# Three head groups' attention values summed into one PSUM bank, in more and shorter pieces, with the side work in other slots

### What is the reference?

```python
q, k, v = proj(wq, bq), proj(wk, bk), proj(wv, bv)      # (B, 16, T, 8)
q, k = _apply_rope(q, cos, sin), _apply_rope(k, cos, sin)
att = softmax(where(causal, q @ k^T / sqrt(8), -1e10))  # (B, 16, T, T)
y = einsum('bhts,bhsd->bhtd', att, v)                   # (B, 16, T, 8)
x = layernorm(x + y.reshape(B, T, C) @ wp.T + bp)
xd, wd = dequantized(mx_fp6(x)), dequantized(mx_fp6(weight))   # blocks of 32
return layernorm(x + xd @ wd.T + bias)
```

### What was edited?

The values of a head now take a 9-row cell (8 values and the sum) in their 32-row quarter. Groups 0, 1 and 2 are laid into three cells side by side and added up in `val_ps` (the other rows of each stationary tile are zeros), so the bank is copied, turned and normalized once for three groups and once for the fourth. The value matmuls of a group are cut into five pieces of 256 columns in five slots, in place of 512, 384 and 128 + 256 columns in three. The tables place the side work in other slots; the second linear product and its residual add move from the next batch's group 0 to the same batch's group 3. The output projection's weight rows are reordered for the new order of the channels.

```diff
-        VALUES_AT = {0: [0], 2: [1], 6: [3, 2]}
+        A, B1, C1, D1, E1 = [(0, 0, 2)], [(0, 2, 4)], [(1, 1, 3)], [(1, 3, 4), (3, 3, 4)], [(2, 2, 4)]
+        VALUES_AT = ({0: A, 1: B1, 4: C1, 5: D1, 6: E1}, {5: A, 6: B1, 7: C1, 8: D1, 9: E1},
+                     {0: A, 1: B1, 4: C1, 5: D1, 6: E1}, {0: A, 1: B1, 2: C1, 3: D1, 4: E1})
...
-        MISC = [((0, 1), "linear"), ((0, 3), "max"), ((0, 5), "q"), ((0, 7), "v"), ((0, 9), "y"),
-                ((1, 1), "y_back"), ((1, 3), "max"), ((1, 5), "project"), ((1, 7), "k"), ((1, 9), "y"),
-                ((2, 4), "max"), ((2, 9), "y"), ((3, 1), "xd_last"), ((3, 3), "max"), ((3, 4), "linear_last"), ((3, 8), "xd"),
-                ((3, 9), "y")]
+        MISC = [((0, 2), "q"), ((0, 3), "max"), ((0, 8), "y"), ((1, 1), "y_back"), ((1, 2), "max"), ((1, 3), "project"),
+                ((1, 4), "k"), ((2, 3), "max"), ((2, 7), "v"), ((3, 1), "xd_last"), ((3, 3), "max"),
+                ((3, 4), "linear_last"), ((3, 5), "xd"), ((3, 6), "y"), ((3, 8), "linear")]
...
+        def value_columns(par, j, g, c):
+
+            first = PAD - CELL * (g % (NG - 1)) + VW * (4 * g + c)
+            return val[par][:, j, first:first + VW]
...
-            def value_part(b, g, j, par):
-
-                n = NG * b + g
-                if j == 0 and not (is_at(b, 0) and g == 0):
-                    pe.wait_ge(y_copied, n)
+            def value_part(b, g, j, lo, hi, par):
+
+                starts = g in (0, NG - 1) and j == 0 and lo == 0
+                if starts and not (is_at(b, 0) and g == 0):
+                    pe.wait_ge(y_copied, 2 * b + y_part(g))
...
-                    last = nc.tensor.matmul(val_ps[32 * c:32 * c + VW, j * P:T],
-                                            val[par][:, j, 4 * g + c, :], pr, start=j == 0, stop=j == 2,
-                                            skip_group_check=True)
+                    last = nc.tensor.matmul(val_ps[32 * c:32 * c + VW, at:at + width],
+                                            value_columns(par, j, g, c), pr, start=starts,
+                                            stop=j == 2 and g in (NG - 2, NG - 1), skip_group_check=True)
...
-            def norm_y(b, g, use):
+            def norm_y(b, y, use):
 
                 use.filled(dve)
-                src = use.ps[:, :].rearrange("p (i c w) -> p i c w", i=NT, w=VW)
-                V.reciprocal(rden[:, :, :], src[:, :, :, D]).then_inc(rden_set, 1)
...
+                to = slice((NG - 1) * y, NG - 1 + y)
+                n = NG - 1 if y == 0 else 1
...
-                        if what == "linear":
-                            add_residual(b - 2, misc_use(b, "linear"), x2, x1_bias, x1b_done)
...
+                        if (g, k) == DVE_AT["add2"] and not first and not last:
+                            add_residual(b - 1, misc_use(b, "linear"), x2, x1_bias, x1b_done)
```

More of the change, by code:

```diff
@@ L59, in build_layer @@
     VW = 32
+    CELL = D + 1
+    PAD = 2 * CELL
     assert C == P and D == 8 and NT == 4 and NG == 4 and B % 2 == 0
@@ L99, in build_layer @@
         ks = [sb(f"ks{i}", [P, 2, NP, T], BF16) for i in range(2)]
-        val = [sb(f"val{i}", [P, NT, H, VW]) for i in range(2)]
+        val = [sb(f"val{i}", [P, NT, PAD + H * VW]) for i in range(2)]
         rowmax = sb("rowmax", [P, 2, 2, 2, 2, 2 * NT, 2])
@@ L110, in build_layer @@
         y_raw = sb("y_raw", [P, 2, T])
-        rden = sb("rden", [P, NT, 4])
-        y_tok = sb("y_tok", [P, NT, H, D])
+        rden = sb("rden", [P, 4 * NT, NG])
+        y_tok = sb("y_tok", [P, 4 * NT, NG, D])
         backT = sb("backT", [P, T])
@@ L265, in stacked_before @@
             return 16 * 4 * f - 16 * 2 * 2
-        MISC = [((0, 1), "linear"), ((0, 3), "max"), ((0, 5), "q"), ((0, 7), "v"), ((0, 9), "y"),
-                ((1, 1), "y_back"), ((1, 3), "max"), ((1, 5), "project"), ((1, 7), "k"), ((1, 9), "y"),
-                ((2, 4), "max"), ((2, 9), "y"), ((3, 1), "xd_last"), ((3, 3), "max"), ((3, 4), "linear_last"), ((3, 8), "xd"),
-                ((3, 9), "y")]
[L275 to L283, removed]
-        POOL_AT = {"bias2_last": (3, 1), "bias1_last": (3, 7), "deviation_last": (3, 6),
[L285 to L288, removed]
@@ L290, in build_layer @@
-        VALUES_AT = {0: [0], 2: [1], 6: [3, 2]}
+        MISC = [((0, 2), "q"), ((0, 3), "max"), ((0, 8), "y"), ((1, 1), "y_back"), ((1, 2), "max"), ((1, 3), "project"),
+                ((1, 4), "k"), ((2, 3), "max"), ((2, 7), "v"), ((3, 1), "xd_last"), ((3, 3), "max"),
+                ((3, 4), "linear_last"), ((3, 5), "xd"), ((3, 6), "y"), ((3, 8), "linear")]
+        ACT_AT = {"xd_last": (3, 2), "half_ulp_last": (2, 2),
+                  "weights": (3, 8), "q_swap": [(0, 2), (0, 3)], "k_swap": [(1, 5), (1, 6)], "y_copy": [(3, 5), (0, 7)],
+                  "y_back": (1, 1), "q_hi": (0, 8), "q_mid": (1, 2), "k_hi": (2, 3), "k_mid": (3, 4),
+                  "xd": (3, 6), "half_ulp": (2, 5), "norm1": [(1, 9), (2, 0), (2, 1), (2, 2)],
+                  "norm2": [(0, 5), (0, 6), (0, 9), (1, 0)]}
@@ new lines, in build_layer @@
+        DVE_AT = {"quantize_last": [(2, 0), (2, 2)], "norm_last": (3, 7),
+                  "weights": [(1, 4), (2, 6), (3, 2)], "y_norm": [(3, 7), (0, 9)],
+                  "stats2": (0, 1), "moments2": (0, 2), "q_cos": (0, 4), "shift2": (0, 5),
+                  "add1": (1, 4), "stats1": (1, 5), "moments1": (1, 6), "k_cos": (2, 1), "shift1": (1, 8),
+                  "block_scales": (2, 3), "binades": (2, 7), "values": (2, 8), "add2": (3, 9)}
+        POOL_AT = {"bias2_last": (3, 1), "bias1_last": (3, 7), "deviation_last": (3, 6),
+                   "deviation2": (0, 3), "q_sin": (0, 4), "q_sum": (0, 6), "bias1": (0, 1), "q_rest": (0, 9), "q_lo": (1, 3),
+                   "deviation1": (1, 6), "k_sin": (1, 7), "k_sum": (2, 1), "over_scales": (2, 4),
+                   "k_rest": (3, 3), "k_lo": (3, 6), "step_down": (2, 6),
+                   "round_add": (2, 8), "round_sub": (2, 8), "dequantize": (3, 0), "bias2": (3, 2)}
@@ L291, in build_layer @@
+        A, B1, C1, D1, E1 = [(0, 0, 2)], [(0, 2, 4)], [(1, 1, 3)], [(1, 3, 4), (3, 3, 4)], [(2, 2, 4)]
+        VALUES_AT = ({0: A, 1: B1, 4: C1, 5: D1, 6: E1}, {5: A, 6: B1, 7: C1, 8: D1, 9: E1},
+                     {0: A, 1: B1, 4: C1, 5: D1, 6: E1}, {0: A, 1: B1, 2: C1, 3: D1, 4: E1})
         FRONT = ["q", "k"]
         LAST = ["xd_last", "linear_last"]
-        BACK = ["y_back", "project", "xd", "linear"]
+        BACK = ["y_back", "project", "xd"]
         def is_at(b, *ns):
@@ L307, in misc_order @@
                     continue
-                if what in FRONT and not has_front(b) or last and (what in ("v", "xd") or what == "max" and g == NG - 1):
+                if what in FRONT and not has_front(b) or last and (what in ("v", "xd", "linear") or what == "max" and g == NG - 1):
                     continue
@@ L311, in misc_order @@
                     continue
-                order.append(((g, k), "weights" if what == "linear" and is_at(b, 1) else what))
+                order.append(((g, k), "weights" if what == "linear" and first else what))
             return order
@@ L373, in max_bank, with cells, y_part @@
             return max_ps[m % 3], m - before
+        def cells(par):
+            return val[par][:, :, PAD:PAD + H * VW].rearrange("p i (h w) -> p i h w", w=VW)
+        def value_columns(par, j, g, c):
+            first = PAD - CELL * (g % (NG - 1)) + VW * (4 * g + c)
+            return val[par][:, j, first:first + VW]
+        def y_part(g):
+            return g // (NG - 1)
         def head(g, c):
@@ L475, in body @@
                     send_max_rows(sp, b, 1, misc_use(b, "max", 0), par)
-                if not is_at(b, 0):
-                    load_residual(sp, b - 1)
                 if not is_at(b, 0, B - 1):
@@ L484, in body @@
                     store(sp, b - 2)
+                load_residual(sp, b)
                 send_max_rows(sp, b, 3, misc_use(b, "max", 2), par)
@@ L492, in _ @@
                 body(b, b % 2)
-            load_residual(sp, B - 1)
             store(sp, B - 2)
@@ L625, in softmax_bank @@
                 last.then_inc(exp_full, 1)
-            def value_part(b, g, j, par):
-                n = NG * b + g
-                if j == 0 and not (is_at(b, 0) and g == 0):
-                    pe.wait_ge(y_copied, n)
-                pe.wait_ge(masked, 5 * n + (2, 4, 5, 4)[j])
+            def value_part(b, g, j, lo, hi, par):
+                starts = g in (0, NG - 1) and j == 0 and lo == 0
+                if starts and not (is_at(b, 0) and g == 0):
+                    pe.wait_ge(y_copied, 2 * b + y_part(g))
+                pe.wait_ge(masked, 5 * (NG * b + g) + (2, 4, 5, 4)[j])
+                at, width = lo * P, (hi - lo) * P
                 for c in range(4):
                     if j == 0:
-                        pr = prob[g % 2][:, c, :]
+                        pr = prob[g % 2][:, c, at:at + width]
                     elif j == 1:
```

(93 more changed lines are left out.)

### What does the profiler show before the change?

How to read it: one execution, slowest core, us unless ns; L and a number is a source line. 1 busy time by engine, 2 the same in 40 slices (tenths; PEclk the granted TensorE clock), 3 DMA queues, 4 the chain that set the end, 5 groups by cost and what they waited for, 6 DMA issues and landing times.

```text
span 392.4 us, 8276 instructions
## 1 busy us (share of the span) xinstructions
PE 358.0 (91%) x2864; PEld 190.8 (49%) x2898; DVE 330.9 (84%) x859; ACT 280.0 (71%) x544; POOL 240.3 (61%) x317
## 2 busy tenths in 40 slices
PE   7889998999999999999999989999999999979753
PEld 2256453464456545554455545654456446534322
DVE  4899999789889898889988988889988998884675
ACT  2677786778768887688758886688767776867421
POOL 6385673275875688376866688467854375544431
PEclk9999999999999999999999999999999999998995
DMA  7355920842065032823075033823065000110100
GB/s 249 106 145 189 167 82 18 187 98 70 14 180 124 3 109 74 182 48 108 4 190 112 1 109 109 164 33 109 1 166 109 28 3 3 29 31 28 28 0 27
DMA packets 27158, 33.69 MB, mean 86 GB/s; under 512 B 3121, under 2 KB 24273, under 8 KB 25745
## 3 DMA queue, kind: packets, MB, share of 16 engines
q1 hardware_dynamic: 26108, 32.25, 32.0%
q10 hardware_dynamic: 1008, 0.92, 0.7%
HBM read 17.96 MB, written 14.68 MB: 83 GB/s over the span
## 4 chain that ended last, share of the span: by engine, by line
PE 53%; DVE 16%; POOL 12%; ACT 8%; issue 5%; DMA 5%; SPq 1%; POOLq 0%; ACTq 0%; DVEq 0%
PE val_ps L642 12%; PE max_ps L601 10%; PE exp_ps L622 9%; DVE rowmax L1106 6%; PE misc L555 5%; PE misc L569 5%; PE max_ps L604 5%; PE misc L562 3%; ACT prob L920 3%; DMA ks<-k_parts 2%; POOL prob L1475 2%; POOL part L520 2%; POOL xq L527 2%; POOL rot_a L510 2%; POOL rot_b L505 2%
## 5 line engine op out<-in xcount | busy, mean ns | idle before, releaser
L1106 DVE TENSOR_REDUCE rowmax<-max_ps 128x1 f32<-128x384 f32 (+2 forms) x448 | 213.5, 528 | 23.1 <-PE max_ps L604 20.5
L920 ACT ACTIVATE prob<-exp_ps 128x512 f32<-128x512 f32 x320 | 185.8, 595 | 64.5 <-PE exp_ps L622 61.7
L1475 POOL TENSOR_SCALAR_AFFINE_SELECT prob<-prob 128x512 f32<-128x512 f32 (+1 forms) x160 | 87.5, 549 | 117.2 <-ACT prob L920 116.5
L622 PE MATMUL exp_ps<-qs,ks 128*128 128x512 bf16 (+2 forms) x509 | 120.8, 301 | 7.1 <-ACT prob L920 5.1
L601 PE MATMUL max_ps<-ks,qs 128*128 128x384 bf16 (+3 forms) x483 | 111.6, 297 | 2.8 <-DVE rowmax L1106 1.5
L642 PE MATMUL val_ps<-prob,val 128*32 128x512 f32 (+1 forms) x992 | 86.7, 445 | 0.5 <-issue 0.5
L604 PE MATMUL max_ps<-causal_bf,ident_bf 128*128 128x256 bf16 (+1 forms) x320 | 80.3, 251 | 3.3 <-POOL prob L1475 1.2
L601 PEld LDWEIGHTS max_ps<-ks,qs 128*128 128x128 bf16 x512 | 44.7, 97 | 78.3 <-issue 41.1
L622 PEld LDWEIGHTS exp_ps<-qs,ks 128*128 128x128 bf16 x512 | 46.5, 98 | 37.4 <-ACT prob L920 19.9
L604 PEld LDWEIGHTS max_ps<-causal_bf,ident_bf 128*128 128x128 bf16 x320 | 31.3, 98 | 11.4
L642 PEld LDWEIGHTS val_ps<-prob,val 128*32 128x32 f32 x992 | 21.6, 109 | 23.1 <-issue 21.0
(11 more groups left out here) (160 smaller groups left out, 386.7 us busy)
## 6 DMA issues: line engine op xcount, KB each, us to landing
qs<-q_parts SPq DMA_DIRECT2D x14, 384.0 KB
ks<-k_parts SPq DMA_DIRECT2D x14, 384.0 KB, 6.4
q_parts<-part SPq DMA_DIRECT2D x8, 384.0 KB, 2.6
k_parts<-part SPq DMA_DIRECT2D x8, 384.0 KB, 2.6
q_parts<-part SPq DMA_DIRECT2D x8, 256.0 KB, 2.9
k_parts<-part SPq DMA_DIRECT2D x8, 256.0 KB, 2.9
x_res<-x SPq DMA_DIRECT2D x8, 256.0 KB, 3.5
xT<-xT SPq DMA_DIRECT2D x7, 256.0 KB, 3.3
```

Source lines behind the costliest of these rows:

```text
L622: last = nc.tensor.matmul(exp_ps[k % 2][:, at:at + T - j * P], ks[par][:, s, p, j * P:(j + 1) * P], qs[par][:, p, j * P:T], start=True, st ...
L920: nc.scalar.activation(prob[g % 2][:, k, :], exp_ps[k % 2][:, :], ACT.Exp, scale=EXP_SCALE).then_inc(exp_done, 1)
L1106: return V.tensor_reduce(to, scores, X, ALU.max)
L1475: G.affine_select(out=at, in_=at, compare_op=ALU.is_ge, fill=0.0, base=0, pattern=pattern, channel_multiplier=-1).then_inc(masked, 1)
```

### How long did it take before?

| | before |
|---|---|
| time, median of 3 (lowest to highest) | 393.55 us (393.16 to 394.17) |
| profiled execution: its time, its span | 394.14 us, 392.4 us |
| TensorE matmul (PE) busy | 358.0 us (91%) |
| VectorE (DVE) busy | 330.9 us (84%) |
| ScalarE (ACT) busy | 280.0 us (71%) |
| GpSimd (POOL) busy | 240.3 us (61%) |
| busy in 190 to 240 us: PE, DVE, ACT, POOL | 48.27, 43.81, 39.01, 36.09 us |
| chain of work that ended last, by engine | PE 53%, DVE 16%, POOL 12%, ACT 8% |
| PE, value matmuls (L642), 992 records | 86.7 us busy |
| PE, transposes of `y_raw` (L555), 124 records | 19.3 us busy |
| ACT, copies of `val_ps` (L926), 31 | 18.3 us busy, 592 ns each |
| PE granted clock, 40 to 340 us | 1.00 |

### What did the forecast say?

The prediction took TensorE's order to bound the middle of the kernel. 7 us saved by turns, 15 us lost to stretches and about 14 us less waiting gave a net gain of about 6 us: 388 us, range 381 to 397 us.

### Faster or slower?

Slower: a run takes 4.8% more time than it did.

The changed kernel takes 412.54 us (411.67 to 414.06) against 393.86 us of the kernel before in the same runs: a ratio of 1.048, 95% interval 1.0458 to 1.0502. It is 18.7 us slower.

A forecast was written before the change was run, and what follows sets the result against it.

The forecast's parts named there:

- 2 us less waiting per batch: TensorE's waits in groups 0, 2 and 3: new tables spread side work, saving about 14 us over seven batches.
- The saving of 7 us by missing turns: On TensorE, 16 of 31 turns of the values go, each holding the engine about 0.43 us: 7 us saved.
- The cost of 15 us for the pieces: On TensorE, two more value stretches for each of 31 groups, each at a fixed 0.24 us: 15 us lost.
- the 8 us net of pieces and turns: TensorE's own work was to grow by some 8 us, from added value stretches against removed turns.
- The strongest counter-case that was named: VectorE's row maxima pace groups 2 and 3, waits shrink under 1 us per batch: 397 us; slower had chance 0.29.

### Why was the prediction wrong?

The prediction said 388 us: 7 us saved by 16 missing turns of the values, 15 us lost by 62 more stretches of value matmuls, and 14 us won back since the new slots would leave 2 us less waiting per batch. The kernel took 412.5 us.

**The main cause of the loss is the new places of the side work, which tie the engines into a longer chain from batch to batch; the shorter value pieces are the second cause.** The first step of GpSimd's split of k now comes last in an unbroken row of rounding, bias and masks. ScalarE has to wait for it (1.25 us) just ahead of the copy of the value bank, whose turn TensorE takes one slot later (it waits 1.33 us), and the load of the next x stands behind the parts of k in SyncE's list and lands only as the next batch's q product, now three slots earlier, wants it. A batch grew from 43.45 to 46.09 us, and seven times that is the loss. With the splits of k alone put back at their former slots the kernel took 406.7 us (5.9 us back); with two more slots between the copies and their turns as well 402.3 us (4.4 us more); with three stretches of values per group as well 397.3 us (5.0 us more). So some 10 of the 18.7 us came back with places in the lists, and 5 with the pieces; 3.4 us did not come back. How much falls to each depends on the order in which they are undone: the pieces alone, put into the kernel before, cost 9.7 us.

**The saving of 7 us by missing turns** was right as work: the turns' busy time halved from 19.3 to 9.8 us. It did not reach the end, since each remaining turn now waited about 1 us (14.5 us in 15 waits).

**The cost of 15 us for the pieces** was right as TensorE's own work: a stretch of 256 columns holds the engine 0.66 us in the changed kernel, 0.23 us beyond its columns, against 0.24 us computed from a stretch of 384. The two pieces of 128 columns that share a slot take no longer than one of 256, so it is the stretch that costs and not the matmul. As time it was worth less: the pieces alone, in the kernel before, cost 9.7 us, and in the changed kernel taking them back gave nothing (412.4 us) until the chain had been opened, and then 5.0 us. The page "TensorEngine Tiling (Array Packing)" of the Trainium skill, section "Key Properties", says that changing the tiling mode drains TensorE; the trace agrees in so far as the single matmul on 32 columns that turns the row maxima also starts 0.31 us after the one before it, where others start after 0.22. The records overlap there all the same (the profile gives the matmul before it 0.38 us), and no run here separates drain from weight load.

**The step that failed is "2 us less waiting per batch".** It took evenly spread busy time for less waiting. The rounding does come earlier (TensorE no longer waits for it, 2.7 us before), but the groups did not become more even in length: groups 0 to 3 lasted 11.5, 11.1, 10.9 and 10.0 us in one batch before, 11.9, 11.9, 9.8 and 12.5 us after, waits included. What was to be read is the distance in slots between each producer and its consumer, engine by engine. The batch grew by 2.64 us; with about 1.1 us of TensorE's own added work (the 8 us net of pieces and turns, over seven to eight batches) that leaves some 1.5 us more waiting where 2 us less was forecast, which over seven batches is 25 us, the whole distance from 388 to 412.5 us. The profiles bear it out: in one batch TensorE had no matmul running for 3.22 us, before for 1.69 us. The table of the kernel before had shown it busy for 48.27 of 50 us, which left little room for 2 us less per batch, even though short waits can hide in overlapping records. The strongest counter-case that was named, a pace set by VectorE's row maxima with the pieces showing in full (397 us), named the wrong engine: VectorE's share of the span fell, and its row maxima waited 50.3 us for TensorE, before 20.5.

**Why single repairs misled.** Slack at the turns alone (two more slots between the copies and them) gave 412.9 us, merged pieces alone 412.4 us: both looked worthless. In the first the turns waited no more, and TensorE waited for the load of x (6.7 us) and for exponentials (14.0 us) instead; in the second the waits at the turns grew from 14.5 to 18.4 us. Both were worth 4 to 5 us once the split of k stood earlier, the merging on top of the slack. The section "Engine vs sequencer instructions" of the Trainium skill's page "PSUM — Partial Sum Buffer" says that the queues of ScalarE, VectorE and GpSimd are strictly first in, first out; the trace agrees, as the copy at 206.47 us stood behind an operation that had waited 1.25 us for GpSimd.

**What is not explained:** with all of this undone and the second layernorm's pieces put off by two slots, the kernel took 395.5 us, a ratio of 1.0047 (1.0021 to 1.0072), still not faster than before, though 16 turns and 16 copies are gone. The longest waits left in that run are for ScalarE (0.96 us in a batch, behind 0.54 us in which it stands for GpSimd's rotation of q) and VectorE (0.37 and 0.54 us); whether other slots would turn the missing turns into a gain was not tried.

### What carries over to other kernels?

Where several engines run in-order lists over repeated batches, read from the trace how far each consumer stands behind its producer, and follow the chain through every list, the DMA issuer's too: spreading the work evenly by busy time says nothing of it. If two repairs each give nothing, look for a common producer before giving them up, since in a closed chain one wait takes over from another. Cutting matmuls into more stretches between others has a price per stretch, here some 0.24 us of TensorE's time, and it bought nothing here; whether it pays where another engine starves for lack of TensorE's slots, no run here shows.

### What was not expected of the hardware?

A stretch of value matmuls on 32-column quarters holds TensorE some 0.24 us beyond its columns at a granted clock of 1.00, whether it has 256, 384 or 512 columns (0.66, 0.88 and 1.09 us) and 8 or 16 records. Moving four small pieces of side work by two or three slots cost 31 us (412.5 to 443.4 us), in the main since the load of x (TensorE waited 24.2 us for it), though it takes but 3 us, was issued behind a store that waited for GpSimd; the granted clock was 0.93 on the mean of 90 to 190 us and 0.50 for 5 us behind one such wait, and the q product right behind that wait of 4.08 us took 2.07 us in place of 1.12.
